# A transformer block in four stages on eight cores: key-side folding of the latent scores, queries tile by tile, and work moved between engines

## The chip, the cores and the metric

The kernel runs on all 8 cores of one Trainium2 chip, each core with its own four examples of 64 tokens (256 rows of x). A core has five engines that run their own instruction lists and wait for each other by semaphores: TensorE (PE, matmuls and transposes, results in PSUM), VectorE (DVE), ScalarE (ACT), GpSimd (POOL) and SyncE (SP, here only DMA issues). SBUF is the working memory, PSUM holds matmul results in banks of 128 x 512 f32. The metric is the device time in microseconds of the slowest core.

## What is computed

```python
def reference(x, ctx, tok, ...):                    # cut
    x = x + l0_attention(layernorm(x), ctx)         # 16 heads of 16; q, k, v and probabilities quantised to 8 bits
    x = x + l0_ffn(layernorm(x))                    # w3(silu(w1 x) * (w2 x)); ternary weights round(tanh(w / s)),
                                                    # inputs rms-normed by g1, g2, g3 and rounded to 127 levels per row
    x = x + l1_attention(layernorm(x), ctx, tok)    # latent attention, below
    x = x + l1_ffn(layernorm(x))                    # silu(gate) * up, rms norm, projection; weights ternary by groups of 64
def l1_attention(q, kv, seg_id, W_kvc, W_dq, W_uq, W_qr, W_uk, W_kr, W_uv, W_o):
    kv_c, q_c = kv @ W_kvc, q @ W_dq                # 64 and 96 latent columns
    q_nope, k_nope = heads(q_c @ W_uq), heads(kv_c @ W_uk)      # 16 heads of 128
    q_rope, k_rope = rope(heads(q_c @ W_qr)), rope(kv_c @ W_kr) # 16 heads of 64, one shared key
    scores = (q_nope . k_nope + q_rope . k_rope) * (128 + 64) ** -0.5   # masked by seg_id
    return heads_joined(softmax(scores) @ heads(kv_c @ W_uv)) @ W_o
```

## The kernel before

The program is four blocks with a barrier between them; times are those of core 0. Stage 1, `l0_keys_values` (0 to 66.75 us), makes quantised queries, keys and values of the first attention. Stage 2, `l0_attention` (to 163.95), is scores, exponentials and sums. Stage 3, `l0_project_ffn` (to 210.3), projects, runs the first FFN and compresses the queries to `qc` (96 x 256). Stage 4, `l1_attention_ffn` (to 274), is the second attention and FFN. Each engine's list is written out by hand, in the order of the code; semaphores alone decide when an entry starts.

Stage 1's end: PE turns tiles of keys and queries into three banks `ps_t`; DVE and ACT move them out alternately (`move_tiles`, `move_group`). The values `vT` (two halves of 128 x 2048) are scaled by an inverse step `vinv` (L625), DVE rounding one half (L626, L627) and ACT the other (L509), with DVE finishing it (L630). PE turns them (`turn_values`) into `ps_v` two banks at a time, so that turns 2 and 3 wait for the copies of 0 and 1 (L514, L634). ACT also makes the ternary weights of the first FFN: `cut_weights(j)` (L468) is Tanh of 128 x 2048 into int8, one for each of three matrices.

Stage 3: two projections give x; for each of two row tiles t DVE adds (`attended`, L1246), measures, multiplies by the gains g1, g2 (`largest`, L1254, both at once, 128 x 512), takes maxima and the inverse step (L1263); ACT rounds (`round_rows`, L1183), PE turns and multiplies (`gate_up`). ACT takes silu (L1193); DVE makes h (L1281, 128 x 512, four of them) and multiplies by g3 (`f_hg`, L1283, 128 x 1024, twice), takes the largest (L1285) and the inverse step `hinv` (L1289). After the product with w3 DVE adds, measures, and subtracts the mean (`f_xc`, L1310); PE turns that, ACT copies it, PE multiplies by W_dq, DVE scales by rstd, PE turns `f_qc_rows` (L1422) and DVE copies it to `qc`. `keep_warm` (L892) issues matmuls whose results are used nowhere: 6 + 6 + 6 + 4 in this stage. W_uq and W_uk are multiplied into `wqk` (`fold_queries`, L855) and W_uv and W_o into `wvo` (`fold_values`, L871, moved by ACT's `move_folded`, L877), three of four folds ahead of the first rounding on ACT. 

POOL makes six groups of ternary weights of the last FFN, `make_groups(n)`: `round_groups` (four instructions, L674 to L677) and `detour` (two, L684, L685), once DVE has their scales (`group_sums`, `group_scales`, L656 to L666). Groups 0 to 2 are made in stage 3, 3 to 5 in stage 4. PE turns a group (`turn_groups`, L700) and ACT moves it (`move_groups`); groups 0 to 3 are gate and up, 4 and 5 the projection.

Stage 4: for each four heads PE makes rotary queries (L1687, two matmuls of 256 columns to a bank, turned by DVE's L1558) and latent queries (L1691, moved by ACT to `qn`), all f32. The scores of example b are 16 pairs of matmuls of 64 columns (L1703, L1704). `shift` (mask, largest, subtract), Exp on ACT, `divide` (sum, inverse), and the product with the inverse, of which POOL makes those of b = 0 to 2 and two of the subtractions. Then `turn_probs`, `weigh`, `project`, the additions (L1591), and the FFN: `gate_up(n)` is 12 matmuls in bf16 parts, `turn_h(n)` turns h and waits for all six groups (`g_moved`, NR = 6), `project_h(t)` (L1761), and the last addition (L1639).

## Time and profile before

| | |
|---|---|
| median of 3 runs | 274.76 us (274.54 to 276.6) |
| time of the profiled execution | 275.73 us |
| its span, core 0, the slowest | 274.0 us |
| spans of the other cores | 269.6 to 273.0 us |
| stages 1, 2, 3, 4 on core 0 | 66.75, 97.20, 46.35, 63.70 us |
| busy in stage 3, PE / DVE / ACT / POOL | 30.30 / 38.91 / 21.92 / 31.58 us |
| busy in stage 4, PE / DVE / ACT / POOL | 56.23 / 42.48 / 20.63 / 35.86 us |

The span is what the trace shows of one execution; the time has some 1.7 us more around it. A row of the timeline gives start, duration, engine, line and operation, and in brackets how long the engine was idle just before and who ended that wait. A row with "x2" stands for that many instructions one behind the other.

### The profile page before, as it was taken

Reading aid. Unit: us, or ns where it says so; the run is one execution under the profiler, and the core shown is the slowest. Engines: PE = TensorE matmul, PEld = TensorE weight load, DVE = VectorE, ACT = ScalarE, POOL = GpSimd, SP = SyncE. Lnnn points to the kernel's source line nnn. Section 1 sums busy time; section 2 is a strip of 40 time slices with the busy share of each in tenths; the row PEclk is TensorE's granted clock in tenths of the full one; section 3 lists DMA queues with packets and bytes.
Section 4 is the critical chain, followed back from the end, with each engine's and each line's share of the span. In section 5 each row is a group of like instructions: output and inputs, shape, how many; then the busy total and the mean of one; then the engine's idle time right before and its main releaser. Section 6 shows DMA issues by size and latency. Waiting matters only on the chain. (4 is left out here: it accounts for less than half of the span.)

```text
span 274.0 us, 5030 instructions; the slowest of 8 cores (269.6 to 274.0 us)
## 1 busy us (share of the span) xinstructions
PE 206.8 (76%) x1945; PEld 137.5 (50%) x1945; DVE 220.2 (80%) x445; ACT 173.3 (63%) x207; POOL 164.2 (60%) x115
## 2 busy tenths in 40 slices
PE   3589998846559766776676598765648999798795
PEld 3465685544225443343343475522426889464474
...
DMA packets 9908, 15.15 MB, mean 55 GB/s; under 512 B 1341, under 2 KB 7549, under 8 KB 9662
## 3 DMA queue, kind: packets, MB, share of 16 engines
...
q14 instruction: 7, 0.06, 0.1%
HBM read 16.16 MB, written 0.26 MB: 60 GB/s over the span
## 5 line engine op out<-in xcount | busy, mean ns | idle before, releaser
L1020 DVE TENSOR_SCALAR_CACHE_REDUCE neg_scores<-ps_s,neg_q_step 128x1024 f32<-128x1024 f32 x64 | 80.2, 1280 | 2.7 <-PE ps_s L967 2.7
L1088 POOL TENSOR_SCALAR probsT<-words 128x2048 bf16<-128x2048 uint8 x31 | 58.5, 1897 | 21.1 <-ACT words L943 13.2
L1049 ACT ACTIVATE probs<-neg_scores,exp_bias 128x2048 uint8<-128x2048 f32 x32 | 63.8, 1996 | 2.5 <-DVE exp_bias L1025 2.5
L967 PE MATMUL ps_s<-kT,qT 128*128 128x512 bf16 x128 | 36.1, 387 | 7.1 <-DVE neg_scores L1020 5.2
L977 PE MATMUL ps_w<-ident,probs 128*128 128x128 bf16 x244 | 19.3, 223 | 17.2 <-DVE words L941 10.0
L977 PEld LDWEIGHTS ps_w<-ident,probs 128*128 128x128 bf16 x244 | 14.9, 99 | 30.1 <-issue 25.9
L527 POOL TENSOR_TENSOR rest<-kf,parts 128x1024 f32<-128x1024 f32 x4 | 8.5, 2128 | 23.7 <-ACT parts L442 23.7
L943 ACT ACTIVATE words<-ps_w 128x1024 uint16<-128x1024 uint16 x20 | 20.3, 1016 | 3.2 <-PE ps_w L977 3.2
L342 PE MATMUL ps_k<-w_qkv,condT 128*128 128x256 f32 x64 | 18.1, 417 | 4.8 <-DMA condT<-in_condT 4.6
L674 POOL TENSOR_TENSOR g_hat<-g_w,g_inv 128x1024 bf16<-128x1024 bf16 x6 | 11.4, 1901 | 16.6 <-issue 9.5
L991 PE MATMUL ps_o<-v_int,probsT 128*128 128x16 bf16 x512 | 17.7, 170 | 4.3 <-POOL probsT L1088 2.3
L967 PEld LDWEIGHTS ps_s<-kT,qT 128*128 128x128 bf16 x128 | 9.1, 97 | 20.5 <-DVE neg_scores L1020 15.4
L991 PEld LDWEIGHTS ps_o<-v_int,probsT 128*128 128x128 bf16 x512 | 16.2, 97 | 5.2 <-POOL probsT L1088 3.0
L342 PEld LDWEIGHTS ps_k<-w_qkv,condT 128*128 128x128 f32 x64 | 12.1, 210 | 9.1 <-DMA w_qkv<-in_W_k 4.8
L373 PE MATMUL ps_v<-condT,w_qkv 128*128 128x512 f32 x32 | 14.5, 595 | 0.0
L684 POOL TENSOR_TENSOR g_hat<-g_hat,g_w 128x1024 bf16<-128x1024 bf16 x6 | 13.6, 2266 | 0.4
L685 POOL TENSOR_TENSOR g_w<-g_w,g_hat 128x1024 bf16<-128x1024 bf16 x6 | 13.5, 2242 | 0.5
L394 PE MATMUL ps_t<-ident,parts 128*128 128x128 bf16 x128 | 9.4, 240 | 5.5 <-DVE kT L579 4.5
L394 PEld LDWEIGHTS ps_t<-ident,parts 128*128 128x128 bf16 x128 | 8.7, 109 | 6.8 <-DVE kT L579 4.9
L1491 ACT ACTIVATE a_qn<-ps_aq 128x512 f32<-128x512 f32 x4 | 2.4, 597 | 15.0 <-PE ps_aq L1691 15.0
L677 POOL TENSOR_TENSOR g_hat<-g_hat,g_scale 128x1024 bf16<-128x1024 bf16 x6 | 11.4, 1899 | 0.5
L529 POOL TENSOR_TENSOR parts<-rest,parts 128x1024 bf16<-128x1024 f32 x4 | 8.5, 2131 | 5.2 <-ACT parts L446 5.2
...
## 6 DMA issues: line engine op xcount, KB each, us to landing
...
g_w<-in_L_ffn_w_gate_up POOLq DMA_DIRECT2D x1, 1024.0 KB, 15.0
...
```

Of the source, the lines that this page charges most:

```text
L342: pe.matmul(ps_k[:, i, :], condT[:, b, tok], w[:, b, D:2 * D], start=(b == 0), stop=False)
L373: last = pe.matmul(ps_v[n % 2][:], w[:, b, 2 * D + c * P:2 * D + (c + 1) * P], condT[:, b, j * 512:(j + 1) * 512], start=(b == 0), stop=(b ...
L394: last = pe.transpose(ps_t[i % TURNED][:, a, :], rows[:, a, :], k.ident16[:])
L684: link(pool.tensor_tensor(hat, hat, w, ALU.subtract))
L685: pool.tensor_tensor(w, w, hat, ALU.add).then_inc(k.g_made, 1)
L943: eng.activation(to, source, ACT.Copy).then_inc(words_by_act, 1)
L967: last = pe.matmul(ps_s[m % SLOTS][:, j * 512:(j + 1) * 512], k.qT[:, t, h % 2, h // 2, :], k.kT[:, h // 2, cols], start=True, stop=True)
L977: last = pe.transpose(to, rows[:, b * P:(b + 1) * P], k.ident16[:])
L991: last = pe.matmul(k.ps_o[:, n * HD0:(n + 1) * HD0], probsT[:, n % BUFS, b, r, :], k.v_int[:, b, r, h * HD0:(h + 1) * HD0], start=(b + r = ...
L1020: vec.tensor_scalar(neg[:, n % NEGS, c * HALF:(c + 1) * HALF], ps_s[m % SLOTS][:], k.neg_q_step[:, t, h:h + 1], None, ALU.mult, ALU.min, a ...
L1049: act.activation(probs[:, n % BUFS, :], neg[:, n % NEGS, :], ACT.Exp, bias=bias[:, n % BUFS:n % BUFS + 1], scale=-1.0, accum_out=k.expsum[ ...
L1088: pool.tensor_scalar(probsT[:, n % BUFS], flat(words[:, n % WORD_BUFS]).bitcast(U8).rearrange("p (b n r) -> p b r n", r=2, n=P), 1.0, 0.0, ...
```

## The change

- Stage 1's end. `cut_weights(1)` moves up behind `cut_weights(0)`; `cut_weights(2)` stands ahead of ACT's last copy. `largest_values(2)` stands ahead of the query moves. DVE moves tiles between the steps of the value rounding. `turn_values` writes four different banks. `weight_levels` reads its sums from PSUM directly.
- Stage 3. The gains g1, g2 are loaded in stage 2's queue, copied by ACT into PSUM (`ps_gains`) and read there. The product with g3 goes to POOL, in four pieces of 128 x 512 (`gain`), and the largest is taken in halves. The subtraction of the mean goes to ACT. One fold stands ahead of the first rounding, not three. The matmuls of `warm` and `keep_warm` become 3 + 3. `fold_queries` gives `wqk` transposed, and a new `fold_keys` multiplies it with the compressed keys to `kk`: 16 matmuls of 256 columns, moved by ACT three times and once by DVE. Sums and scales of groups 2 to 5 are made later. POOL does group 0, the rounding of group 1, the four products, the rest of group 1, and the rounding of group 2.
- Stage 4. The latent queries and their moves are gone: `score_latent(b)` multiplies `kk` with `qc`, two matmuls of 512 columns, and each score keeps the rotary matmul. Rotary queries are made by token tile: four matmuls of 128 columns to a bank, eight times, the first four for examples 0 and 1. Subtractions, and the products of b = 2 and 3, are all on DVE; POOL has products 0 and 1, the rest of group 2, and groups 3 to 5. `turn_h(0)` waits for no group; groups 4 and 5 are turned after `gate_up(2)` and `gate_up(3)`. The largest and the sums go to PSUM.

```diff
-                    need(pe, (v_by_vec, v_by_act)[n % 2], n // 2)
-                    turned = ps_v[n % 2][:].bitcast(BF16).rearrange("p (i c n) -> p i c n", i=per, c=KB)
+                    turned = v_banks[n].rearrange("p (i c n) -> p i c n", i=per, c=KB)
...
             cut_weights(0)
+            cut_weights(1)
...
             move_tiles(QUERY_TILES, QUERY_TILES + 2 * NT)
-            cut_weights(1)
...
-            act.activation(flat(k.v_int[:, 2:4]), ps_v[1][:].bitcast(BF16), ACT.Copy).then_inc(v_by_act, 1)
             cut_weights(2)
+            act.wait_ge(v_turned, 4)
+            act.activation(flat(k.v_int[:, 6:8]), v_banks[3], ACT.Copy)
...
-            largest_values(0)
-            largest_values(1)
+            for j in range(3):
+                largest_values(j)
             move_tiles(QUERY_TILES, QUERY_TILES + 2 * NT)
-            largest_values(2)
...
-            link(vec.tensor_scalar(vT[:, 1, :], vT[:, 1, :], vinv[:, 1:2], ROUNDER, ALU.mult, ALU.add))
+            vec.tensor_scalar(vT[:, 1, :], vT[:, 1, :], vinv[:, 1:2], ROUNDER, ALU.mult, ALU.add).then_inc(v_by_vec, 1)
+            move_tiles(first, first + 2)
+            vec.wait_ge(v_by_vec, 1)
             vec.tensor_scalar(vT16[:, 1, :], vT[:, 1, :], ROUNDER, None, ALU.subtract).then_inc(v16_ready, 1)
-            move_group(2)
+            move_tiles(first + 2, first + 6)
...
+def fold_keys(k, pe, a, to):
+
+    for i in range(2):
+        for r in range(2):
+            half = slice(r * KVC, (r + 1) * KVC)
+            last = pe.matmul(to[r][0:QC, i, :], k.wqk[half, 2 * a + i, :], k.kvT[half, r, :], start=True, stop=True)
+    last.then_inc(k.kk_made, 1)
...
-EARLY_FOLDS = 3
+EARLY_FOLDS = 1
...
+                act.activation(flat(xc[:, t]), k.x[:, t, :], ACT.Identity, bias=minus_mean[:, t:t + 1]).then_inc(centred, 1)
...
+            act.activation(ps_gains, k.gains[:], ACT.Copy).then_inc(gains_ready, 1)
...
-            for a in range(EARLY_FOLDS):
-                move_folded(k, act, a, ps_vo[a % 2])
...
-            group_sums(k, vec, 2, 4)
-            group_scales(k, vec, 2, 4)
...
-                                              norm["mv"][:, t, 0:1], gains[:], ALU.subtract, ALU.mult))
+                                              norm["mv"][:, t, 0:1], ps_gains, ALU.subtract, ALU.mult))
...
-            vec.wait_ge(gains_loaded, 3 * DMA)
...
-                vec.tensor_tensor(hg[:, t], flat(h[:, t]), gain3[:], ALU.mult).then_inc(hg_ready, 1)
-                vec.wait_ge(hg_ready, t + 1)
-                link(vec.tensor_reduce(hmax[:, t:t + 1], hg[:, t], AX.X, ALU.max, apply_absolute_value=True))
+                    if n == 1:
+                        group_sums(k, vec, 2, 3, to=ps_sums)
+                        group_scales(k, vec, 2, 3, sums=ps_sums)
+            for t in range(NT):
+                for j in range(2):
+                    vec.wait_ge(hg_ready, 2 * t + j + 1)
+                    link(vec.tensor_reduce(hmax2[:, t, j:j + 1], hg[:, t, j * N2:(j + 1) * N2], AX.X, ALU.max, apply_absolute_value=True))
...
-                vec.tensor_scalar(flat(xc[:, t]), k.x[:, t, :], k.norm2["mv"][:, t, 0:1], None, ALU.subtract).then_inc(centred, 1)
+                vec.tensor_scalar(minus_mean[:, cols[t]], k.norm2["mv"][:, t, 0:1], -1.0, None, ALU.mult).then_inc(mean_ready, 1)
...
-            pool.wait_ge(level_ready, 2 * NT)
-            make_groups(k, pool, 1)
...
-            make_groups(k, pool, 2)
+            ternary_groups(k, pool, 1)
+            pool.wait_ge(gain3_loaded, DMA)
+            for n in range(2 * NT):
+                gain(n)
+            scale_groups(k, pool, 1)
+            detour(k, pool, 1)
+            ternary_groups(k, pool, 2)
...
-            warm(6)
+            warm(3)
...
-            for a in range(EARLY_FOLDS, FOLDS):
-                fold_values(k, pe, a, ps_vo[a % 2])
-            turn_groups(k, pe, 0, ps_g[0])
+            fold_values(k, pe, 1, ps_vo[1])
+            fold_values(k, pe, 2, ps_vo[0])
             pe.wait_ge(h_ready, 2 * NT)
-            pe.wait_ge(k.vo_moved, FOLDS)
-            pe.wait_ge(hinv_ready, 1)
-            keep_warm(pe, k.ps_o[:], k.ident16[:], k.tern[:, 0, 0:512], 6)
+            fold_keys(k, pe, 0, ps_kk[KEYS_TO[0]])
+            pe.wait_ge(k.g_scaled, 3)
+            fold_keys(k, pe, 1, ps_kk[KEYS_TO[1]])
+            fold_values(k, pe, 3, ps_vo[1])
...
+            fold_keys(k, pe, 2, ps_kk[KEYS_TO[2]])
+            pe.wait_ge(added, NT)
+            fold_keys(k, pe, 3, ps_kk[KEYS_TO[3]])
...
-            make_groups(k, pool, 3)
-            round_groups(k, pool, 4)
...
+            scale_groups(k, pool, 2)
+            detour(k, pool, 2)
+            round_groups(k, pool, 3)
...
+            detour(k, pool, 3)
+            make_groups(k, pool, 4)
...
+            def rotate(n):
+                t, g = divmod(n, G)
+                need(pe, rope_ready, n - 1)
+                if n == G + 1:
+                    pe.wait_ge(k.g_scaled, 5)
+                for h in range(4):
+                    last = pe.matmul(ps_r[t][g % 2][:, h, :], k.wqr[:, 4 * g + h, :], k.qc[:, t * P:(t + 1) * P], start=True, stop=True)
...
+            def score_latent(b):
+                keys = slice(b * S, (b + 1) * S)
+                for r in range(2):
+                    pe.matmul(ps_s[b][r * S:(r + 1) * S], k.qc[:, keys], k.kk[:, r, :, keys], start=True, stop=False)
...
-                    last = pe.matmul(to, qn[:, p, keys], k.kvT[:, r, keys], start=False, stop=True)
...
-                pe.wait_ge(k.g_moved, NR)
...
```

ACT, stage 1's end, from the last query tiles (`qT`) to the block's end; `tern8` is the result of `cut_weights`, `vT` the value rounding, `kT` the key tiles, `v_int` a turned value copy. Before:

```order
L457 ACTIVATE qT<-ps_t0 128x1024
L457 ACTIVATE qT<-ps_t2 128x1024
L468 ACTIVATE tern8<-w123,w_inv 128x2048
L509 ACTIVATE vT<-vT,consts,vinv 128x2048
L457 ACTIVATE kT<-ps_t1 128x8x128
L457 ACTIVATE kT<-ps_t0 128x8x128
L457 ACTIVATE kT<-ps_t2 128x8x128
L457 ACTIVATE kT<-ps_t1 128x8x128
L514 ACTIVATE v_int<-ps_v1 128x1024
L468 ACTIVATE tern8<-w123,w_inv 128x2048
```

The same place on ACT in the changed kernel:

```order
L469 ACTIVATE qT<-ps_t0 128x1024
L469 ACTIVATE qT<-ps_t2 128x1024
L521 ACTIVATE vT<-vT,consts,vinv 128x2048
L469 ACTIVATE kT<-ps_t1 128x8x128
L469 ACTIVATE kT<-ps_t0 128x8x128
L469 ACTIVATE kT<-ps_t2 128x8x128
L469 ACTIVATE kT<-ps_t1 128x8x128
L480 ACTIVATE tern8<-w123,w_inv 128x2048
L526 ACTIVATE v_int<-ps_k 128x1024
```

The Tanh ahead of the value rounding has left; the last Tanh now stands ahead of the copy.

DVE, middle of stage 3, from the four h to the inverse step (`f_h` is h, `f_hg` its product with g3). Before:

```order
L1281 SCALAR_TENSOR_TENSOR f_h<-ps_fh0,f_level,f_sil 128x512
L1281 SCALAR_TENSOR_TENSOR f_h<-ps_fh1,f_level,f_sil 128x512
L1283 TENSOR_TENSOR f_hg<-f_h,gain3 128x1024
L1285 TENSOR_REDUCE f_hmax<-f_hg 128x1
L1281 SCALAR_TENSOR_TENSOR f_h<-ps_fh2,f_level,f_sil 128x512
L1281 SCALAR_TENSOR_TENSOR f_h<-ps_fh0,f_level,f_sil 128x512
L1283 TENSOR_TENSOR f_hg<-f_h,gain3 128x1024
L1285 TENSOR_REDUCE f_hmax<-f_hg 128x1
L1287 TENSOR_SCALAR f_hstep<-f_hmax,f_hfloor 128x1 x2
L1289 RECIPROCAL f_hinv<-f_hstep 128x1 x2
```

The same place on DVE in the changed kernel, from behind the second h (g_w, g_scale, g_inv belong to weight group 2):

```order
L668 TENSOR_REDUCE ps_ft<-g_w 128x16
L678 TENSOR_SCALAR ps_ft<-ps_ft 128x16
L679 TENSOR_SCALAR g_scale<-ps_ft 128x16
L680 RECIPROCAL g_inv<-g_scale 128x16
L1360 SCALAR_TENSOR_TENSOR f_h<-ps_fh2,f_level,f_sil 128x512
L1360 SCALAR_TENSOR_TENSOR f_h<-ps_fh0,f_level,f_sil 128x512
L1367 TENSOR_REDUCE f_hmax2<-f_hg 128x1 x2
L1368 TENSOR_SCALAR f_hmax<-f_hmax2 128x1
L1367 TENSOR_REDUCE f_hmax2<-f_hg 128x1 x2
L1368 TENSOR_SCALAR f_hmax<-f_hmax2 128x1
L1370 TENSOR_SCALAR f_hstep<-f_hmax,f_hfloor 128x1 x2
L1372 RECIPROCAL f_hinv<-f_hstep 128x1 x2
```

Both products are gone from DVE, the sums and scales of group 2 stand between the first two h and the last two, and the maxima stand behind all h.

PE, start of stage 4 (`a_qr` the rotary queries, `ps_aq0` to `ps_aq2`, `ps_ax`, `ps_as0`, `ps_as1` banks). Before:

```order
L1687 MATMUL ps_aq0<-qc,wqr 128x256 x2
L1687 MATMUL ps_aq1<-qc,wqr 128x256 x2
L1691 MATMUL ps_aq2<-qc,wqk 128x256 x2
L700 MATMUL ps_ap<-ident16,g_w 128x128 x8
```

The same place on PE in the changed kernel:

```order
L1792 MATMUL ps_aq0<-qc,wqr 128x128 x4
L1792 MATMUL ps_aq1<-qc,wqr 128x128 x4
L1792 MATMUL ps_aq0<-qc,wqr 128x128 x4
L1792 MATMUL ps_aq1<-qc,wqr 128x128 x4
L1798 MATMUL ps_as0<-kk,qc 64x512 x2
L1798 MATMUL ps_as1<-kk,qc 64x512 x2
L1805 MATMUL ps_as0<-kT1,a_qr 64x64 x16
L1805 MATMUL ps_as1<-kT1,a_qr 64x64 x16
L1792 MATMUL ps_aq2<-qc,wqr 128x128 x4
```

Scores of examples 0 and 1 now stand ahead of the second half of the rotary queries, and the latent queries (`wqk`) and the turn of group 2 are gone from this place.

## Rows read from the trace of the kernel before

**Rows 1.** Windows, core 0: stretch, length, PE PEld DVE ACT POOL busy (count), clock, DMA.
```profile
0.00:66.75 66.75, 51.10 (x344) 36.72 (x344) 45.59 (x81) 42.59 (x46) 24.63 (x29) 0.97 0.36 103
66.75:163.95 97.20, 69.21 (x925) 40.49 (x925) 93.24 (x179) 88.13 (x92) 72.18 (x45) 0.96 0.34 74
163.95:210.30 46.35, 30.30 (x184) 18.51 (x185) 38.91 (x88) 21.92 (x36) 31.58 (x19) 0.87 0.05 18
210.30:274.00 63.70, 56.23 (x492) 41.73 (x492) 42.48 (x97) 20.63 (x33) 35.86 (x23) 0.96 0.02 5
```

**Rows 2.** Timeline at stage 1's end: start, duration, engine, line, operation, out<-in, idle before.
```profile
40.96 1.06 ACT L442 ACTIVATE parts<-kf 128x1024 bf16<-128x1024 f32 x1 [2.05 <-PE ps_t L394]
...
55.61 1.29 DVE L626 TENSOR_SCALAR vT<-vT,vinv 128x2048 f32<-128x2048 f32 x1
...
56.14 2.09 ACT L509 ACTIVATE vT<-vT,consts,vinv 128x2048 f32<-128x2048 f32 x1
...
64.49 2.00 ACT L468 ACTIVATE tern<-w,w_inv 128x2048 int8<-128x2048 f32 x1
```

**Rows 3.** Timeline of stage 3, rows of tile 0 and what rounds them.
```profile
170.16 0.42 DVE L1246 TENSOR_TENSOR x<-ps_fh,x 128x256 f32<-128x256 f32 x1 [1.32 <-DMA gain<-in_L_ffn_g]
...
171.62 1.27 DVE L1254 SCALAR_TENSOR_TENSOR f_xg<-x,mv_ln,gains 128x512 f32<-128x512 f32 x1
...
174.20 0.22 DVE L1263 RECIPROCAL f_inv<-f_step 128x1 f32<-128x1 f32 x2
...
175.88 0.60 ACT L877 ACTIVATE wvo<-ps_fh 128x512 f32<-128x512 f32 x1 [0.31 <-PE ps_fh L871]
...
176.34 0.74 DVE L1254 SCALAR_TENSOR_TENSOR f_xg<-x,mv_ln,gains 128x512 f32<-128x512 f32 x1
...
176.37 1.08 ACT L1183 ACTIVATE f_rounded<-f_xg,consts,f_inv 128x256 f32<-128x256 f32 x2
```

**Rows 4.** Timeline of stage 3 and 4: products, maxima, steps, one product on POOL.
```profile
183.41 2.93 DVE L1283 TENSOR_TENSOR f_hg<-f_h,gain 128x1024 f32<-128x1024 f32 x1
...
185.50 0.69 ACT L1193 ACTIVATE f_sil<-ps_fh,f_level 128x512 f32<-128x512 f32 x1 [0.18 <-PE ps_fh L1373]
...
187.63 1.41 DVE L1281 SCALAR_TENSOR_TENSOR f_h<-ps_fh,f_level,f_sil 128x512 f32<-128x512 f32 x2
...
189.07 2.53 DVE L1283 TENSOR_TENSOR f_hg<-f_h,gain 128x1024 f32<-128x1024 f32 x1
...
193.26 0.22 DVE L1289 RECIPROCAL f_hinv<-f_hstep 128x1 f32<-128x1 f32 x2
...
233.00 1.04 POOL L1675 TENSOR_TENSOR a_probs<-a_ex,a_total 128x512 f32<-128x512 f32 x1
```

**Rows 5.** Timeline of stage 3's end: centring, warm-up matmuls, query transposes.
```profile
200.23 3.98 DVE L1310 TENSOR_SCALAR f_xc<-x,mv_ln 128x256 f32<-128x256 f32 x2
...
207.21 1.91 PE L892 MATMUL ps_ft<-tern,ident 128*128 128x512 bf16 x4
...
208.92 0.63 PE L1422 MATMUL ps_fh<-ident,f_qc_rows 128*96 128x128 f32 x2
```

**Rows 6.** One window of core 0 at stage 3's end, columns as in group 1.
```profile
206.00:208.00 2.00, 2.00 (x9) 1.51 (x9) 1.79 (x11) 0.26 (x1) 0.27 (x1) 0.50 0.00 0
```

**Rows 7.** Timeline of stage 4: query matmuls, first addition, POOL's last group, last FFN.
```profile
210.31 3.75 PE L1687 MATMUL ps_aq<-qc,wqr 96*128 96x256 f32 x8 [0.76 <-PEq L1166]
...
218.58 1.89 PE L1687 MATMUL ps_aq<-qc,wqr 96*128 96x256 f32 x8
...
241.95 0.42 DVE L1591 TENSOR_TENSOR x<-ps_as,x 128x256 f32<-128x256 f32 x1 [2.61 <-PE ps_as L1724]
...
249.83 2.18 POOL L685 TENSOR_TENSOR g_w<-g_w,g_hat 128x1024 bf16<-128x1024 bf16 x1
...
256.95 0.66 PE L1754 MATMUL ps_ap<-ident,h_h 128*128 128x128 f32 x4 [1.43 <-ACT wpT L711]
...
271.32 0.48 DVE L1639 SCALAR_TENSOR_TENSOR x<-ps_as,h_rms,x 128x256 f32<-128x256 f32 x1
```

More of the change, by code:

```diff
@@ L105, in vec_chain, with pool_chain, link @@
     return link
+def pool_chain(k, pool):
+    def link(*several):
+        for ins in several:
+            k.pool_count += 1
+            ins.then_inc(k.pool_steps, 1)
+        pool.wait_ge(k.pool_steps, k.pool_count)
+    return link
 def rsqrt(vec, link, y, v, tmp):
@@ L853, in fold_queries @@
     pe.wait_ge(k.qk_loaded, 3 * DMA)
-    for h in range(H1 // 2):
-        last = pe.matmul(to[:, h, :], k.uqT[:, j * (H1 // 2) + h, :], k.ukT[:, j * (H1 // 2) + h, :], start=True, stop=True)
+    for n in range(H1 // 2):
+        p, r = divmod(n, 2)
+        h = j * (H1 // 2) + n
+        last = pe.matmul(to[r * KVC:(r + 1) * KVC, p, :], k.ukT[:, h, :], k.uqT[:, h, :], start=True, stop=True)
     last.then_inc(k.qk_made, 1)
@@ L1213, in _ @@
             silu(3)
+            act.activation(k.unused[:], k.ones[:, 0:1], ACT.Sqrt)
             square(1)
@@ L1351, in _ @@
                 fold_queries(k, pe, j, ps_qk[j])
-            for a in range(EARLY_FOLDS):
-                fold_values(k, pe, a, ps_vo[a % 2])
             pe.wait_ge(k.tern_ready, NW)
@@ L1488, in _ @@
         def _(act):
-            for g in range(G):
-                act.wait_ge(q_made, 3 * g + 3)
-                act.activation(qn[:, 2 * g:2 * (g + 1), :], ps_q[2][:], ACT.Copy).then_inc(nope_ready, 1)
-                if g == 1:
-                    move_groups(k, act, 2, ps_g4[0])
+            act.activation(k.unused[:], k.ones[:, 0:1], ACT.Exp)
             def exp(b):
@@ L1583, in _ @@
-            shift(0)
-            for b in range(BO):
-                if b + 1 < BO:
-                    shift(b + 1)
-                divide(b)
+                link(vec.tensor_reduce(totals[b], ex[:, b], AX.X, ALU.add))
+                inverse = vec.reciprocal(totals[b], totals[b])
+                if b < 2:
+                    inverse.then_inc(inverse_ready, 1)
+                else:
+                    link(inverse)
+                    vec.tensor_tensor(probs[:, b], ex[:, b], totals[b].unsqueeze(2).to_broadcast([P, HP, S]), ALU.mult).then_inc(probs_by_vec, 1)
@@ new lines, in _ @@
+            group_sums(k, vec, 3, 4, to=ps_sums[0])
+            rope(0)
+            rope(1)
+            group_scales(k, vec, 3, 4, sums=ps_sums[0])
+            rope(2)
+            rope(3)
+            group_sums(k, vec, 4, 5, to=ps_sums[1])
+            group_scales(k, vec, 4, 5, sums=ps_sums[1])
+            shift(0)
+            rope(4)
+            shift(1)
+            rope(5)
+            divide(0)
+            rope(6)
+            rope(7)
+            divide(1)
+            shift(2)
@@ L1589, in add @@
+            shift(3)
+            divide(2)
+            divide(3)
+            vec.wait_ge(probs_by_vec, 1)
+            group_sums(k, vec, 5, NR, to=ps_last_sums)
+            group_scales(k, vec, 5, NR, sums=ps_last_sums)
             def add(t):
@@ L1762, in project_h @@
                 last.then_inc(h_projected, 1)
-            for b in range(BO):
-                score(b)
-                if b == 1:
-                    turn_groups(k, pe, 3, ps_g4[1])
+            for n in range(G):
+                rotate(n)
+            score_latent(0)
+            score_latent(1)
+            score(0)
+            score(1)
+            for n in range(G, 2 * G):
+                rotate(n)
+            score_latent(2)
+            score_latent(3)
+            score(2)
+            score(3)
             turn_probs(0)
@@ L1788, in _ @@
             turn_h(0)
-            for n in range(2, 2 * NT):
-                gate_up(n)
-                turn_h(n - 1)
+            gate_up(2)
+            turn_groups(k, pe, 4, ps_g4[1])
+            turn_h(1)
+            gate_up(3)
+            pe.wait_ge(hT_ready, 2)
+            turn_groups(k, pe, 5, ps_g4[1])
+            turn_h(2)
+            pe.wait_ge(k.g_moved, NR)
             project_h(0)
```

281 lines of the change are left out of this document (154 added, 127 removed).

## Prediction, made before the changed kernel ran

> **What bounds the kernel now.** I read the four stages first [rows 1]: no engine is busy all through any of them, and in stage 3 (46.35 us) the busiest, DVE, has 38.91, in stage 4 (63.70) PE has 56.23. The stages are separated by barriers, so a saving is worth what it takes off the end of its own stage. Then I read the timeline of each stage that the change touches, and in it the bracket that says who ended an idle time. Stage 2 (97.20 us) has two small loads more in its queue and no other edit; I take 0 for it.
>
> At stage 1's end ACT is late: DVE has the inverse step and starts its own rounding at 55.61, while ACT's rounding starts at 56.14, behind a Tanh, and a last Tanh of 2.00 us from 64.49 ends the stage's work at 66.49 [rows 2]. Earlier the same engine stands idle for 2.05 us ahead of 40.96 [rows 2].
>
> In stage 3 one chain passes from row tile to row tile. It starts late by a wait of 1.32 us for the load of the gains at 170.16; a product with them takes 1.27 us at 171.62 and 0.74 at 176.34; the inverse step starts at 174.20, but the rounding that needs it starts at 176.37, behind a move of folded weights that ran from 175.88 [rows 3]. Then the products with g3 hold DVE for 2.93 and 2.53 us [rows 4], and the subtractions of the mean for 3.98 [rows 5]. While POOL is at work these DVE instructions take far longer than neighbours that read PSUM, such as the 1.41 us for two h at 187.63 [rows 4].
>
> In stage 4 `turn_h(0)` starts at 256.95, 46.65 us behind the stage's start at 210.30, after a last wait of 1.43 us for the move of POOL's last group, whose last instruction ended at 249.83 + 2.18 = 252.01. The first addition starts at 241.95, and the last instruction of DVE ends at 271.80 [rows 7].
>
> **Stage 1, about -1.0 us.** The Tanh of 2.00 us fits into the idle 2.05 us in front of 40.96 [rows 2]: I cost it at nothing there; without that cover it would delay the key parts by up to 2.0. ACT's value rounding then starts at the inverse step instead of 56.14, a gain of 0.5 to 1.0. The tile moves between DVE's roundings shift by one instruction and balance out. The turned values need no bank back, so the end is ACT's last Tanh (2.00) and the copy behind it (a move of 128 x 1024; I take the 1.06 of the equal-sized 40.96 row), against a Tanh alone before; but the Tanh no longer waits for the turns. I put the end near 65.8 where it was 66.49, plus a little on DVE: **-1.0, from -2.3 to -0.3**.
>
> **Stage 3, about -8.3 us.** Step by step, each figure a shift against the time before:
> 1. No wait for the gains (1.32) and a product at the unstalled 0.74 instead of 1.27 (0.53) bring the inverse step 1.85 earlier. The rounding itself loses its delay behind the moves: 176.37 less the end of the inverse, 174.42, is 1.95 [rows 3]. That is 3.8; I take off 0.3 for the copy of the gains that ACT now does. Rounding: **-3.5**, bounds -2.5 and -3.8.
> 2. The last two h ended at 187.63 + 1.41 = 189.04, though the silu for them was done at 185.50 + 0.69 = 186.19. DVE was late by the first product of 2.93 and its maximum. Without these, silu sets h, a further 1.7 earlier: h ends at about 183.85, **-5.2** [rows 4].
> 3. From the end of h to the end of the inverse step, 193.26 + 0.22, were 4.44 us: product 2.53, maximum, two small steps. Now POOL makes two pieces behind the last h; an f32 product of 128 x 512 took it 1.04 at 233.00 [rows 4], so about 2.1 at most, then half a maximum and the steps, 3.9 in all. **-5.7**. The bounds are 2.5 (one piece late) and 6 (POOL still in a weight instruction when h comes).
> 4. The matmuls of `fold_keys` stand in PE's idle time here, and their moves cost DVE some 0.5: the means come **-5.2** earlier.
> 5. The subtractions leave DVE (3.98 us for two, [rows 5]); on ACT two moves of 128 x 256 are about 0.6 each, by half of the 1.08 that stands for the two roundings of the same size [rows 3]. That is -2.8. But folds 2 and 3 stand ahead of the turn on PE, eight matmuls of 256 columns f32, four of which took 1.89 [rows 7], so up to 1.9 for each fold; most of it beside the work with w3. I count -2.0 to -2.8, sum **-7.4**.
> 6. `warm(4)` ran from 207.21 to 209.12 and the query transposes stood right behind it, at 208.92 (ends are modelled) though their rows came before [rows 5]: its removal gives 0.9. **-8.3, from -9.5 to -6.5**: the stage ends near 202.0.
>
> Step 3 is the place where moving work could cost. By the rows DVE took 2.93 + 2.53 = 5.46 us for the products and POOL would need 4 x 1.04 = 4.16 [rows 4], so the move pays by itself and takes DVE's stall away as well. A rule speaks against it: the Trainium skill, page "GPSIMD Engine Reference", section "4.1 Engine selection", puts elementwise work on two inputs on VectorE and gives GpSimd as about half as fast there. By that rule, worked out as an estimate on 0.71 us for one h of the same size on DVE, a piece would take 1.4 on POOL instead of 1.04, the two last pieces would end 0.7 later, and the sum would be 264.2.
>
> **Stage 4, about -2.0 us.** All from the stage's start S (210.30 before).
> 1. The latent queries (eight matmuls of 256 columns, four of them 1.89, so 3.8) leave PE [rows 7]; the scores keep their size, since two matmuls of 512 columns stand for sixteen of 64. Scores of examples 0 and 1 start behind half of the rotary queries. DVE now sets the pace with all subtractions and two products more, and reads PSUM. I count its first addition at S + 26.3 instead of S + 31.65, -5.4.
> 2. `turn_h(0)` follows the first addition by 241.95 to 256.95, 15.0 us, of which 1.43 is the wait for the group and the turn of group 5 ahead of it costs some 0.5. So it comes at about S + 39.8 instead of S + 46.65.
> 3. The tail was 271.80 - 256.95 = 14.85. Two turns of groups stand in it now, with a move on ACT behind each that the next turn waits for: 1.6 each, 3.2 in all, so about 18.2. DVE's end: S + 58.0 instead of S + 61.5, -3.5.
> 4. POOL: the rest of group 2, rounding of 3, two products, the rest of 3 and two whole groups. Group 5 took 241.41 to 252.01, 10.6; counted up with the waits for the probabilities POOL ends near S + 42.8, or S + 45.3 with a slow start. PE wants the last group at about S + 47. So POOL no longer sets the end.
> 5. The clock: the granted clock was 0.50 in the last part of stage 3 [rows 6], which is 1.2 GHz of the two levels, behind a stretch where PE stood idle and waited for the subtractions; the eight records of the first rotary matmuls took 3.75 where eight later ones took 1.89 [rows 7]. At such a start the new stage is S + 60 to 62, at full clock S + 57.7 to 59. PE is busier than before ahead of the stage's end, by the folds, but has 16 warm-up matmuls less. I take the middle: **-2.0, from -3.8 to +0.5**.
>
> **Sum.** -1.0 - 8.3 - 2.0 = -11.3. The profiled execution's own time is 275.73 (span 274.0 and 1.7 around it), so 264.4. The median of the runs is 274.76, 0.97 under it; against the median it is 263.5.
>
> **Rivals.**
> A. TensorE stays at 1.2 GHz for longer. For it: the clock was already 0.50 at stage 3's end with 22 warm-up matmuls [rows 6], and 16 of them go. Against it: the folds fill some gaps. Price: the folds and the query matmuls, 7 to 10 us of f32 work, would take up to as much again, of which a part is hidden: 3 to 8 us, 266 to 272. The Trainium skill, page "TensorE: Matmul & The Clock Gate", section "What's actually happening", says that the throttled state is the default and that activity releases it, which speaks for this rival; the low row behind idle time agrees [rows 6].
> B. POOL's chain still bounds the last FFN: each microsecond by which it ends past S + 47 adds one. It needs a start late by 4 us, as where the probabilities 0 and 1 come late. 265 to 270.
> C. The edits only exchange stalls: POOL's products are slowed by DVE as DVE was by POOL, reads from PSUM do not free DVE, moves on ACT queue behind others. What speaks for it is that POOL works all through stage 3 (31.58 of 46.35 [rows 1]). Only the load wait and the folds, 3 us at most, are left: 271 to 274.
> D. Slower: the clock stays at 1.2 GHz from stage 4's start through the scores. PE's work there is, at the full clock, 7.0 of rotary queries, 3.4 latent and 3.8 scores, 14.2; doubled it adds 14. It decides from about 11.3 us of addition, so nearly all of it has to run at the low level: 275 to 278. Against it: before, eight records were back at 1.89 by 218.58, 8 us into the stage [rows 7].
> E. Better than summed: stage 4 starts at full clock and stage 1 reaches its upper bound: 255 to 260.
>
> **Chances.** As summed (260 to 268) 0.68, A 0.13, B 0.06, C 0.05, D 0.02, E 0.06. The range is 258 to 270: it holds the first case, half of E and most of B and A. About 1 per cent, 2.7 us, is what a measurement of this kernel can tell from no change. Faster by more than that (below 272.0) are the first case, E, B, most of A and half of C: 0.93. Same 0.05, slower 0.02.
>
> **What would show it.** Right: the rounding of tile 0 starts some 8.9 us behind stage 3's first row instead of 12.4; the product with g3 stands on POOL at about 1.04 a piece and `hinv` follows the last h by under 4; the subtraction on ACT takes about 0.6; stage 3 is 38 us long; `turn_h(0)` waits for h alone, and the last group is made before S + 47. Wrong: stage 3 over 42 us, POOL pieces of 1.5 us or more, DVE rows that read PSUM still at twice their time, a clock of 0.50 beyond 8 us into stage 4, or a wait for `g_w` at the last turns.

## The result, and the profile after

The changed kernel took 265.38 us (median of 4 runs, 264.75 to 267.37) beside 275.68 for the kernel before on the same chip: a ratio of 0.964, 95% interval 0.959 to 0.968. Forecast were 263.5, range 258 to 270. The slowest core's span went from 274.0 to 263.0 us. In some executions of any of these kernels the cores of one die show a lower granted clock and the time is some per cent longer; the times and ratios below leave those out.

The stages tell more than the sum. On each core I took the first rows of the stages (the first score matmul of stage 2, the reciprocal that opens stage 3, the first rotary matmul of stage 4) and the span's end; the table has the means over the eight cores, of one profiled execution of each kernel.

| stage, mean of 8 cores | before | after | difference | forecast |
|---|---|---|---|---|
| 1 | 67.9 | 65.7 | -2.2 | -1.0 |
| 2 | 97.0 | 96.8 | -0.2 | 0 |
| 3 | 45.2 | 36.1 | -9.1 | -8.3 |
| 4 | 61.4 | 63.0 | +1.6 | -2.0 |
| span | 271.6 | 261.6 | -10.0 | -11.3 |

So the sum came out near the forecast, while stage 4 went the other way. The profile shown before was core 0, whose stage 4 took 63.6 us by these rows where the seven others took 61.1 to 61.2; on core 0 itself stage 4 became 0.7 shorter (62.9). The profile after is that of core 6, its slowest. Its four stages, as in [rows 1] (the last figures are clock, DMA share, GB/s):

```profile
0.00:65.90 65.90, 51.97 (x344) 37.52 (x346) 45.43 (x80) 42.93 (x47) 24.62 (x29) 0.97 0.37 104
65.90:162.20 96.30, 69.34 (x904) 41.03 (x919) 93.20 (x179) 87.81 (x92) 72.19 (x45) 0.93 0.35 77
162.20:198.40 36.20, 26.17 (x209) 16.25 (x207) 27.73 (x88) 26.29 (x48) 29.24 (x19) 0.95 0.05 15
198.40:263.00 64.60, 55.65 (x394) 39.77 (x396) 45.60 (x108) 18.52 (x30) 38.59 (x23) 0.92 0.02 5
```

In stage 3 DVE's busy time fell from 38.91 to 27.73 us. In stage 4 TensorE's granted clock was 0.92 on the mean.

Stage 1's end, the timeline of the same core, answers to [rows 2]:

```profile
37.10 3.90 ACT L480 ACTIVATE tern<-w,w_inv 128x2048 int8<-128x2048 f32 x2
...
55.51 2.09 ACT L521 ACTIVATE vT<-vT,consts,vinv 128x2048 f32<-128x2048 f32 x1 [0.64 <-DVE vinv L634]
55.51 1.29 DVE L636 TENSOR_SCALAR vT<-vT,vinv 128x2048 f32<-128x2048 f32 x1
...
62.48 1.99 ACT L480 ACTIVATE tern<-w,w_inv 128x2048 int8<-128x2048 f32 x1
...
64.38 1.01 ACT L526 ACTIVATE v_int<-ps_k 128x1024 bf16<-128x1024 bf16 x1
```

Both early Tanh stand in the former gap, the two roundings start together, and the last copy of ACT ends the work 9.88 us behind them.

Stage 3, the timeline, answers to [rows 3 to 5]; it starts at 162.79 here:

```profile
162.79 0.35 DVE L1314 RECIPROCAL share<-expsum 128x32 f32<-128x32 f32 x1 [0.64 <-PEq L1015]
...
166.60 0.42 DVE L1325 TENSOR_TENSOR x<-ps_fh,x 128x256 f32<-128x256 f32 x1 [2.66 <-PE ps_fh L1438]
...
168.06 0.74 DVE L1333 SCALAR_TENSOR_TENSOR f_xg<-x,mv_ln,ps_o 128x512 f32<-128x512 f32 x1
...
170.12 1.09 ACT L1247 ACTIVATE f_rounded<-f_xg,consts,f_inv 128x256 f32<-128x256 f32 x2 [0.76 <-DVE f_inv L1342]
...
180.52 2.50 POOL L1410 TENSOR_TENSOR f_hg<-f_h,gain 128x512 f32<-128x512 f32 x2 [0.39 <-DVE f_h L1360]
...
184.96 0.22 DVE L1372 RECIPROCAL f_hinv<-f_hstep 128x1 f32<-128x1 f32 x2
...
192.19 0.91 ACT L1266 ACTIVATE f_xc<-x,f_minus_mean 128x256 f32<-128x256 f32 x2
```

The rounding of tile 0 waits for its step alone and starts 7.3 us into the stage, where it was 12.4. POOL's pieces take 1.25 each, not 1.04. The subtraction takes 0.91 for both.

Stage 4, the timeline, answers to [rows 7]:

```profile
198.43 5.44 PE L1792 MATMUL ps_aq<-qc,wqr 96*128 96x128 f32 x32 [1.79 <-PEq L1232]
203.80 1.94 PE L1798 MATMUL ps_as<-kk,qc 96*64 96x512 f32 x8
205.57 2.04 PE L1805 MATMUL ps_as<-kT,a_qr 128*64 128x64 f32 x64
...
212.17 1.16 PE L1792 MATMUL ps_ax<-qc,wqr 96*128 96x128 f32 x8 [1.49 <-DVE a_qr L1656]
213.25 3.68 PE L1798 MATMUL ps_aq<-kk,qc 96*64 96x512 f32 x8
216.72 3.56 PE L1805 MATMUL ps_aq<-kT,a_qr 128*64 128x64 f32 x64
...
228.16 0.36 DVE L1703 TENSOR_TENSOR x<-ps_as,x 128x256 f32<-128x256 f32 x1
...
239.49 2.12 POOL L711 TENSOR_TENSOR g_w<-g_w,g_hat 128x1024 bf16<-128x1024 bf16 x1
...
242.75 0.60 PE L1859 MATMUL ps_ap<-ident,h_h 128*128 128x128 f32 x4
...
247.54 0.66 PE L1859 MATMUL ps_ao<-ident,h_h 128*128 128x128 f32 x4 [1.16 <-ACT wpT L737]
...
252.39 3.72 PE L1866 MATMUL ps_ax<-wpT,h_hT 128*128 128x256 f32 x16 [0.71 <-ACT wpT L737]
...
260.31 0.48 DVE L1751 SCALAR_TENSOR_TENSOR x<-ps_as,h_rms,x 128x256 f32<-128x256 f32 x1
```

The same latent matmuls take 1.94 us for examples 0 and 1 and 3.68 for 2 and 3, the same scores 2.04 and 3.56. What stands between them is a wait of 1.49 us for DVE. The windows of that place show the clock (the third figure from the end):

```profile
208.00:210.00 2.00, 2.00 (x19) 1.88 (x18) 1.97 (x4) 0.63 (x1) 1.92 (x2) 1.00 0.04 8
210.00:212.00 2.00, 0.67 (x7) 0.48 (x5) 1.93 (x4) 0.46 (x1) 0.92 (x1) 1.00 0.00 0
212.00:214.00 2.00, 1.83 (x10) 1.26 (x12) 1.97 (x5) 0.17 (x1) 0.91 (x1) 0.81 0.00 0
214.00:216.00 2.00, 2.00 (x8) 0.59 (x6) 0.89 (x3) 0.00 (x0) 1.13 (x2) 0.50 0.00 0
```

While PE waited, DVE was full (1.93 of 2.00) with the shift of example 1; then TensorE went on at 0.50, which is 1.2 of 2.4 GHz. The stage has another such stretch at its start, where the first rotary matmuls take 5.44 us.

### The profile page after: what moved, and what is told of

It reads as the page before. It is cut to its first block and busy times, and to the rows that moved or that the text cites. A ratio compares the mean times of both kernels' runs of the same rounds, so it can differ in the third digit from the quotient of the medians.

```text
span 263.0 us, 4864 instructions; the slowest of 8 cores (260.8 to 263.0 us)
## 1 busy us (share of the span) xinstructions
PE 203.1 (77%) x1845; PEld 134.6 (51%) x1865; DVE 212.0 (81%) x455; ACT 175.5 (67%) x214; POOL 164.6 (63%) x116
## 5 line engine op out<-in xcount | busy, mean ns | idle before, releaser
L1145 POOL TENSOR_SCALAR probsT<-words 128x2048 bf16<-128x2048 uint8 x31 | 58.5, 1897 | 21.6 <-ACT words L1000 13.3
L1024 PE MATMUL ps_s<-kT,qT 128*128 128x512 bf16 x114 | 34.9, 405 | 9.0 <-DVE neg_scores L1077 5.9
L1034 PE MATMUL ps_w<-ident,probs 128*128 128x128 bf16 x244 | 20.0, 228 | 15.1 <-DVE words L998 9.4
L1034 PEld LDWEIGHTS ps_w<-ident,probs 128*128 128x128 bf16 x244 | 15.8, 103 | 28.4 <-issue 25.6
L354 PE MATMUL ps_k<-w_qkv,condT 128*128 128x256 f32 x64 | 18.9, 431 | 4.6 <-DMA condT<-in_condT 4.3
L710 POOL TENSOR_TENSOR g_hat<-g_hat,g_w 128x1024 bf16<-128x1024 bf16 x6 | 12.8, 2133 | 0.4
L711 POOL TENSOR_TENSOR g_w<-g_w,g_hat 128x1024 bf16<-128x1024 bf16 x6 | 12.7, 2118 | 0.5
L573 DVE TENSOR_REDUCE ps_small<-ps_k 128x64 f32<-128x1024 f32 x4 | 4.9, 1229 | 8.1 <-PE ps_k L341 8.1
L406 PEld LDWEIGHTS ps_t<-ident,parts 128*128 128x128 bf16 x128 | 8.1, 103 | 5.7 <-DVE kT L590 3.0
## 6 DMA issues: line engine op xcount, KB each, us to landing
w<-in_L_ffn_w2T SPq DMA_DIRECT2D x1, 1024.0 KB, 15.6
w<-in_L_ffn_w3T SPq DMA_DIRECT2D x1, 1024.0 KB, 18.2
g_w<-in_L_ffn_w_gate_up POOLq DMA_DIRECT2D x1, 1024.0 KB, 15.6
```

What stands on the lines that cost most here:

```text
L354: pe.matmul(ps_k[:, i, :], condT[:, b, tok], w[:, b, D:2 * D], start=(b == 0), stop=False)
L406: last = pe.transpose(ps_t[i % TURNED][:, a, :], rows[:, a, :], k.ident16[:])
L710: link(pool.tensor_tensor(hat, hat, w, ALU.subtract))
L711: pool.tensor_tensor(w, w, hat, ALU.add).then_inc(k.g_made, 1)
L1024: last = pe.matmul(ps_s[m % SLOTS][:, j * 512:(j + 1) * 512], k.qT[:, t, h % 2, h // 2, :], k.kT[:, h // 2, cols], start=True, stop=True)
L1034: last = pe.transpose(to, rows[:, b * P:(b + 1) * P], k.ident16[:])
```

## The experiments

**What the clock costs in stage 4.** Stage lengths below are means of the eight cores in one profiled execution, if nothing else is said. Theory T: stage 4 lost its gain to these two slow stretches. Rival R: the chain of DVE and POOL sets the stage, and the clock costs nothing that counts. The first edit puts the rotary multiplication that PE waits for ahead of the shift, on DVE:

```diff
             rope(4)
-            shift(1)
             rope(5)
+            shift(1)
```

> Stage 4 of the changed kernel took 63.0 us on the mean of the cores, where the prediction had S + 58 or so at full clock. Theory T: it lost its gain to two stretches in which TensorE fell to 1.2 GHz, one at the stage's start and one after TensorE waited 1.49 us for the rotary multiplication of queries (the second half's second bank), which stands on VectorE behind the shift of example 1. Here that multiplication stands ahead of the shift, so the wait goes and, by T, the second slow stretch with it: the wait 1.5 and the slow matmuls some 3.3 (latent 3.68 for 1.94, scores 3.56 for 2.04), less 0.7 for the later shift: stage 4 at 58.5 to 60, time 260.5 to 262. Rival R: VectorE's and GpSimd's chain sets the stage and the clock costs nothing that counts: stage 4 at 61.5 to 62.8, time 264 to 265.5.

Measured: ratio to before 0.953 (0.949 to 0.958), 264.81 to 265.62 us where the kernel before took 276.64 to 279.11 on that chip. The changed kernel's ratio had been 0.964 (0.959 to 0.968), measured apart from this, so the gain is small, and the 260.5 to 262 of T were missed. The profiled execution was one of 635.17 us, so its trace says nothing of stage 4. A second run, for a trace:

> The kernel with the multiplication first once more, for its trace. Theory T: no slow stretch after the fourth of the later rotary groups; the slow start stays, on most cores, so stage 4 is 61 to 61.8 with it and 59 without it. Rival R: a slow stretch later in the stage all the same, 62.5 to 63.5.

Stage 4 was 61.0 us on the mean of the cores, 60.5 to 60.6 on five of them, 59.1 on one, and 61.9 and 63.9 on two. On the core with 63.9 the slow stretch of the start runs on into the scores of examples 0 and 1 (latent 3.68, scores 3.39), while the matmuls behind the moved multiplication were at 1.94 and 2.08. So the second stretch had gone on all eight, as T says, and the length by core goes with the first. This run alone doesn't decide.

The wait was then filled instead, with nothing reordered:

```diff
             for n in range(G, 2 * G):
+                if n == 2 * G - 1:
+                    keep_warm(pe, ps_p0[:, 0:P], k.ident[:], k.ident[:], 6)
                 rotate(n)
```

> Nothing is reordered: six idle f32 matmuls of 128 columns stand on TensorE in front of the last rotary queries, where it waits 1.49 us. Theory T (the fall of the clock costs, not the wait): the clock stays at full, latent queries about 1.94 and scores about 2.04, stage 4 some 3 us shorter, about 60, time near 262. Rival R: no change, 62.7 to 63.5, time 265 to 266. If only the order counts, this run shows nothing and the one with the multiplication first shows a gain.

Stage 4 took 61.2 us on the mean (58.8 and 58.9 on two cores, 61.5 to 61.8 on five, 63.6 on one), where T had about 60; the ratio was 0.950 (0.944 to 0.956). Its slowest core, timeline:

```profile
208.35 3.68 PE L1798 MATMUL ps_as<-kk,qc 96*64 96x512 f32 x8
...
218.08 1.50 PE L949 MATMUL ps_ap<-ident 128*128 128x128 f32 x12
219.74 1.16 PE L1792 MATMUL ps_ax<-qc,wqr 96*128 96x128 f32 x8 [0.15 <-DVE a_qr L1656]
220.83 1.94 PE L1798 MATMUL ps_aq<-kk,qc 96*64 96x512 f32 x8
222.60 2.04 PE L1805 MATMUL ps_aq<-kT,a_qr 128*64 128x64 f32 x64
```

PE is held up by the same multiplication as before, and still the later matmuls run at full clock, here and on the seven other cores. What is left is the stretch at the start, which the two cores with 58.8 and 58.9 don't have. This speaks for T and against R.

Then the border of the stages, six matmuls ahead of the barrier:

```diff
             last.then_inc(qc_turned, 1)
+            warm(6)
```

> Six idle matmuls of 512 columns more stand at stage 3's end, behind the query transposes, where TensorE has only the barrier before it. Theory T: the first slow stretch goes, the first sixteen rotary matmuls take 3.6 to 4 instead of 5.4 to 6.7, and stage 4 gets 1.5 to 3 shorter: 60 to 61.5, stage 3 unchanged at 36.1 or up to 0.3 longer; time 262.5 to 264. Rival R: the matmuls are in the way or the clock falls anyway at the next gap: 62.7 to 63.5, time 265 to 266.

Stage 4: 60.9 us on the mean, stage 3 36.4, ratio 0.945 (0.939 to 0.951). The first rotary matmuls took 3.97 to 3.99 us on all eight cores. The wait of 1.49 stands on all eight too, but what came behind it differs. Core 6, then core 1:

```profile
213.85 1.16 PE L1793 MATMUL ps_ax<-qc,wqr 96*128 96x128 f32 x8 [1.49 <-DVE a_qr L1657]
214.94 1.94 PE L1799 MATMUL ps_aq<-kk,qc 96*64 96x512 f32 x8
...
210.06 1.16 PE L1793 MATMUL ps_ax<-qc,wqr 96*128 96x128 f32 x8 [1.49 <-DVE a_qr L1657]
211.15 3.68 PE L1799 MATMUL ps_aq<-kk,qc 96*64 96x512 f32 x8
```

On cores 4, 6 and 7 the clock stayed up and stage 4 took 58.8 to 58.9; on the other five it fell and stage 4 took 61.5 or 63.1. So with the same instructions and the same wait the slow stretch alone costs 2.6 to 4.3 us. Why three cores kept the clock no run shows. Both edits together:

> Both edits, the multiplication first and the six matmuls at the border. Theory T: both slow stretches go, stage 4 at 56.5 to 58.5, which is where the prediction had it at full clock; time 258.5 to 260.5. Rival R: 61.5 to 62.8, time 264 to 265.5.

Stage 4 took 59.1 to 59.2 us on all eight cores, ratio 0.944 (0.939 to 0.949), 262.01 to 263.04 us where the kernel before took 276.64 to 279.11. The timeline of its slowest core, to be held against the one of the changed kernel:

```profile
202.01 3.99 PE L1793 MATMUL ps_aq<-qc,wqr 96*128 96x128 f32 x32 [0.49 <-PEq L1232]
205.93 1.94 PE L1799 MATMUL ps_as<-kk,qc 96*64 96x512 f32 x8
...
213.63 1.94 PE L1799 MATMUL ps_aq<-kk,qc 96*64 96x512 f32 x8
216.54 2.08 PE L1806 MATMUL ps_aq<-kT,a_qr 128*64 128x64 f32 x64 [0.97 <-DVE a_qr L1657]
```

So no core has a slow stretch, and the spread between cores (61.6 to 64.5) went with them: from 63.0 to 59.1, 3.9 us, is what they cost in that profile. The wait itself hardly counts, as the three cores above, with the wait and without a slow stretch, were no slower (58.8 to 58.9). Nor is 3.9 a fixed price. In three runs further down, which undid edits of stage 3 alone, stage 4 had the changed kernel's instructions, and its length again went with the time at 0.50 near its start: 61.8 us in two of them, where seven cores had 6.8 us of it, and 64.6 in the third, where the cores had 9.4 to 14.1. The expected 56.5 to 58.5 was missed by 0.6, and in time the two edits together can't be told from the six matmuls alone (0.944 and 0.945).

The changed kernel did not run beside these four. To see whether a difference between chips was read as an effect, it ran once more, on the chip of the second run with the multiplication first and of the last two kernels below:

> The changed kernel once more beside the others on one chip: stage 4 at 61.6 to 64.6 by core, its length going with the number of slow stretches that a core shows; time within 1 per cent of 265.4. If the chip and not the order made stage 4 of the experiments shorter, stage 4 is 59 to 60 here too.

Ratio 0.956 (0.951 to 0.961), stages 65.7, 96.8, 35.9, 62.9 us on the mean, by core 61.5 to 64.5 in stage 4: as in the first profile, and 2.0 longer than the 61.0 of the multiplication first on the same chip.

**The parts of stage 3 and 1.** Five edits of the change were undone, in four kernels of one execution each. The folds, the warm-up matmuls and stage 4's new order were not taken apart. The table has times from the stage's first row, mean of eight cores; the columns without "ends" have starts, and "sums early" is the kernel that also has the Tanh back.

| kernel | first addition | rounding of tile 0 | last h ends | hinv ends | copy of turned rows | stage 3 |
|---|---|---|---|---|---|---|
| before | 6.52 | 11.83 | 23.90 | 28.36 | 39.88 | 45.2 |
| changed | 3.90 | 7.42 | 18.98 | 22.86 | 31.46 | 36.1 |
| sums early | 4.86 | 8.33 | 19.74 | 23.62 | 32.12 | 36.9 |
| gains from SBUF | 3.90 | 8.01 | 20.33 | 24.21 | 32.78 | 37.5 |
| g3 on DVE | 4.09 | 7.61 | 19.51 | 24.71 | 34.37 | 38.1 |
| mean on DVE | 3.96 | 7.48 | 18.83 | 22.71 | 33.87 | 38.5 |

The gains, read from SBUF:

```diff
-                                              norm["mv"][:, t, 0:1], ps_gains, ALU.subtract, ALU.mult))
+                                              norm["mv"][:, t, 0:1], k.gains[:], ALU.subtract, ALU.mult))
```

> The product with the gains g1, g2 reads them from SBUF instead of PSUM; the copy into PSUM stays. If the operand in PSUM is what keeps VectorE free of GpSimd's work, the two products take 1.2 to 1.4 instead of 0.74 and stage 3 is 0.5 to 1.2 longer, 36.6 to 37.3. If only the earlier load counted, they take 0.74 and stage 3 stays at 36.1 to 36.3.

Each product took 1.42 to 1.46 us on core 0 where it took 0.74 with the operand in PSUM, and stage 3 was 1.3 longer, a little over the 1.2 expected:

```profile
169.70 1.42 DVE L1333 SCALAR_TENSOR_TENSOR f_xg<-x,mv_ln,gains 128x512 f32<-128x512 f32 x1
174.39 1.46 DVE L1333 SCALAR_TENSOR_TENSOR f_xg<-x,mv_ln,gains 128x512 f32<-128x512 f32 x1
```

The first reading holds: where the operand lies counts, not only when it was loaded. It counts while POOL works: in both rows POOL had its weight instructions beside the product, and in the kernel before, with both operands in SBUF and POOL idle, the second product took 0.74 (the row at 176.34 in [rows 3]).

The product with g3 back on DVE:

```diff
+                vec.tensor_tensor(hg[:, t], flat(h[:, t]), gain3[:], ALU.mult).then_inc(hg_ready, 2)
...
-            for n in range(2 * NT):
-                gain(n)
```

> The product with g3 is made on VectorE again, one of 128 x 1024 behind each pair of h. The prediction's step 3: VectorE pays 2.5 to 2.9 for each, the inverse step comes 2 to 4 later, stage 3 at 38 to 40. The rule on engine selection, as a rival: with GpSimd idle there now (it waits for the rounded rows) the product takes about 1.2, against two pieces of 1.25 on GpSimd, and stage 3 stays at 35.6 to 36.6.

Stage 3 took 38.1 us, as step 3 had it, but not for step 3's reason: a whole product of 128 x 1024 took only 1.17 and 1.23 us, for POOL was idle then. So what the product would cost on DVE while POOL works, which was step 3's price, this run doesn't show.

```profile
183.04 1.40 DVE L1360 SCALAR_TENSOR_TENSOR f_h<-ps_fh,f_level,f_sil 128x512 f32<-128x512 f32 x2
184.53 1.23 DVE L1366 TENSOR_TENSOR f_hg<-f_h,gain 128x1024 f32<-128x1024 f32 x1
185.68 1.40 DVE L1370 TENSOR_REDUCE f_hmax<-f_hg 128x1 f32<-128x512 f32 x2
```

What costs is the place: on DVE the product stands between h and the four half maxima, and from the last h to hinv are 5.2 us instead of 3.9. On POOL it runs beside the maxima of the other tile. (All maxima stand behind both products here, in the changed kernel's order.)

The subtraction of the mean back on DVE:

```diff
-                vec.tensor_scalar(minus_mean[:, cols[t]], k.norm2["mv"][:, t, 0:1], -1.0, None, ALU.mult).then_inc(mean_ready, 1)
+                vec.tensor_scalar(flat(xc[:, t]), k.x[:, t, :], k.norm2["mv"][:, t, 0:1], None, ALU.subtract).then_inc(centred, 1)
```

> The subtraction of the mean is made on VectorE again. The prediction's step 5: about 4 us for the two while GpSimd makes a weight group, the turn of the centred rows starts 2.5 to 3 later and the inverse root behind them 3.5 to 4, stage 3 at 38.5 to 40. Rival: the stall was of that place and time alone, the two take 0.8, stage 3 at 36.3 to 36.9.

The two took 3.80 us on seven cores (2.51 on core 0), with POOL at work beside them, and stage 3 was 2.4 longer, at the lower end of step 5's reading. Its slowest core:

```profile
196.42 3.80 DVE L1391 TENSOR_SCALAR f_xc<-x,mv_ln 128x256 f32<-128x256 f32 x2
```

The sums of the weight groups and the Tanh, in one kernel, each in its own stage:

```diff
             cut_weights(0)
-            cut_weights(1)
...
+            cut_weights(1)
             act.wait_ge(v_steps, NV + 3)
...
+            group_sums(k, vec, 2, 4)
+            group_scales(k, vec, 2, 4)
```

> Two edits that lie in two stages, apart by a barrier, are undone together. In stage 1 the second Tanh stands ahead of ScalarE's value rounding again. Theory: ScalarE's rounding starts about 0.7 to 1.0 later than VectorE's and the stage's last copy ends 0.5 to 1.0 later, measured from VectorE's rounding; rival: the turns on TensorE set the end and nothing moves. In stage 3 the sums and scales of groups 2 and 3 stand ahead of the first addition on VectorE again, a work of 3.7 us (2.28 + 0.81 and two small ones). Theory: this was the term that the prediction left out of its first step, the first rounding starts 1.5 to 2.4 later and stage 3 takes 37.6 to 38.5 instead of 36.1; rival: the sums fit into the wait for the projection, stage 3 at 36.0 to 36.4.

The Tanh: from DVE's value rounding to the last ACT row of the stage were 11.42 us before, 10.38 in the changed kernel, and 11.60 with the Tanh back (means of eight cores). So it is worth 1.2, a little over the expected 0.5 to 1.0. The value rounding itself came 1.1 earlier with the change (54.97 for 56.07), and most of that stayed (55.23) with the Tanh back. The sums: the rounding of tile 0 came 0.9 later and stage 3 was 0.8 longer, half of what I had expected; most of the 3.7 us does lie in the wait for the projection. The edits undone in stage 3 come to some 6.5 of its 9.1 us (0.8, 1.3, 2.0 and 2.4), if they add; the rest no run takes apart.

**A better tail.** The tail's waits for ACT's moves (1.16 and 0.71 above) can be avoided with a free bank (`ps_last`, the bank `ps_as1`) and an earlier turn; ACT's two moves stand ahead of the third and fourth silu then, and `turn_h` waits for no group:

```diff
+            turn_groups(k, pe, 4, ps_last)
             gate_up(2)
-            turn_groups(k, pe, 4, ps_g4[1])
             turn_h(1)
+            pe.wait_ge(k.g_moved, NR - 1)
+            turn_groups(k, pe, 5, ps_last)
             gate_up(3)
```

> Groups 4 and 5 are turned one matmul group earlier and into a bank of their own, so that the turns of h no longer wait for their moves on ScalarE (1.16 and 0.71 us in the changed kernel). The prediction's step 3 of stage 4 put 3.2 us of the tail on these turns and moves. Theory: stage 4 gets 1.5 to 2.0 shorter, 61.0 to 61.5 on the mean of the cores, time 263 to 264. Rival: GpSimd's last group is now waited for, or the tail hangs on the chain of silu, product and turn, and stage 4 stays at 62.5 to 63.2, time 265 to 266.

Stage 4 took 60.2 us, 2.7 less than the 62.9 of the changed kernel beside it, ratio 0.948 (0.943 to 0.952). Some of the 2.7 is the clock again: from the first `turn_h` to DVE's end were 18.0 to 18.2 us in the changed kernel and are 15.7 to 15.8 here, a gain of 2.4 where 1.5 to 2.0 were expected. All three edits:

> The multiplication first, the six matmuls at the border, and the groups turned earlier. If the gains add, stage 4 takes 57.0 to 57.8 (59.1 with the first two), time 259.5 to 261.5. If GpSimd's last group then sets the end, 58.5 to 59.3.

Stage 4 took 57.1 us (56.8 on six cores, 58.0 and 58.2 on the two others), ratio 0.939 (0.934 to 0.943), median 259.46 beside 264.43 and 264.67 for the changed kernel and 275.17 to 277.89 for the kernel before on that chip. The gains add, and POOL's last group isn't the bound.

## Why the prediction came out as it did

The time lay in the range and the direction was right, yet two errors of opposite sign stand behind that: stages 1 and 3 gave 2.0 us more than summed (11.3 for 9.3), stage 4 gave 3.6 less. That the sum came so near is in part luck.

- Stage 1, forecast -1.0, measured -2.2. From the value rounding to the last copy the work is 1.0 us shorter, and the Tanh's part of it was sized about right (1.2 by the run that undid it). Left out was that the inverse step itself comes earlier, 1.1 us. Of this, 0.6 lies between the first query move on DVE and the rounding (3.87 us for 4.47), where a maximum was moved forward. The other 0.5 stands already at the stage's first reduction on DVE (16.04 for 16.53), which starts between 16.0 and 17.1 in the other runs with the same stage 1, so it can't be put down to the change.
- Stage 3, steps 1 to 6. Rounding -4.4 (forecast -3.5), last h -4.9 (-5.2), hinv -5.5 (-5.7), turned rows copied -8.4 (-7.4), end -9.1 (-8.3), as means of the eight cores; on core 0, from which the forecast was read, the rounding moved by 5.1 and the end by 10.0. Step 1 was short by the term that the sums of groups left DVE's start (0.7 to 0.9 by its run). In step 3 a piece on POOL takes 1.25 us, between the 1.04 of the row and the 1.4 of the estimate by the rule; the end of hinv moved as forecast. In step 5 the moves on ACT took 0.91 for two. What the steps blamed, DVE's long rows while POOL works, is borne out for the gains and the subtraction; for the product with g3 the run shows the place in DVE's list as the cost.
- The Trainium skill, page "GPSIMD Engine Reference", section "4.1 Engine selection", gives GpSimd about half of VectorE's speed on two inputs. The trace agrees: two pieces 2.50 us on POOL, 1.17 to 1.23 for the same elements on DVE while POOL was idle. But on the faster engine the stage was 2.0 longer, since the maxima stand behind the product there.
- Stage 4, step 5 failed: "The clock: ... I take the middle". (The middle of its bounds is -1.7, not -2.0.) A slow start was allowed for; a second slow stretch, behind a wait that the change itself brings (rotary queries by tile, their multiplication behind a shift on DVE), was not seen. The prediction's own sign of being wrong came, a clock of 0.50 beyond 8 us into the stage: the window from 214 is 15.6 us in. In the first addition the two stretches show: S + 29.7 on core 6 instead of S + 26.3, and S + 24.8 with both gone, so step 1 had sized DVE's pace 1.5 too long. Step 3, the tail, was right: 18.2 forecast, from 242.75 to 260.79 are 18.04 measured. So was step 4: POOL ended at 241.61, S + 43.2, between its 42.8 and the 45.3 with a slow start. With both stretches gone stage 4 takes 59.1, so that DVE, some 2.2 us ahead of the span's end, ends near S + 57.0, a little under the S + 57.7 of the full-clock case.
- A second cause for that error: the trace of core 0 was taken for the kernel's. Its stage 4 began slow (8 records in 3.75 us, [rows 7]), the other cores' didn't, so that 2.5 us of the supposed saving were core 0's own. Like for like, with no slow stretch before or after, stage 4 goes from 61.1 to 59.1: the 2.0 of the forecast, which had come as the middle between two states of the clock.
- Rival A's mechanism came beside the forecast, at 3.9 us of its 3 to 8: the first slow stretch went with six warm-up matmuls put back, as A has it, while the second stands behind a wait, which A doesn't name. B and D did not come. Nor did C: on core 0 a piece on POOL took 1.27 us with DVE at work beside it for 0.4 us or for 1.2, and DVE's products from PSUM stayed at 0.74. The Trainium skill, page "TensorE: Matmul & The Clock Gate", section "What's actually happening", says that activity releases the throttle. The filled wait agrees as far as it goes: with TensorE at work in it the latent matmuls took 1.94 us instead of 3.68.
